# Gate and up groups between the pieces of the last attention division, and other moves in an attention and mixture-of-experts kernel

### What is the reference?

```python
# x: (8, 4096, 1024); 16 heads of 64; 16 experts of width 512, top 2; shared branch of width 1024
q, k, v = x @ Wq, x @ Wk, x @ Wv                       # split into 16 heads of 64
w = softmax(q k^T / sqrt(64))                          # over all 4096 positions, no mask
x1 = layernorm(x + (w v) @ Wo + bo)
xf = x1.reshape(T, 1024)
shared = silu(xf @ Sg) * (xf @ Su) @ Sd
probs = softmax(xf @ Wr)                               # 16 experts
topk_p, topk_i = top_k(probs, 2)
cw[t, topk_i] = topk_p
routed = sum_e cw[:, e] * ((silu(xf @ Wg[e]) * (xf @ Wu[e])) @ Wd[e])
out = layernorm(x1 + routed + shared)
```

### What was edited?

The first four gate and up groups of shared tile 0 are issued between the work on block 27 and the output matmuls of blocks 28 to 31, whose four banks include the two psS banks that the groups use. Their products (`h_mult`) stand between VectorE's steps of block 27 and around the last division; the fourth product is behind the division, and the output matmuls claim the banks behind the products. The tile's transposed rows are loaded earlier, and the buffer `ss` lies elsewhere, clear of what is still in use. ScalarE's exponential of the routing stands behind the fourth SiLU. `ranks` moves behind the down groups of tile 0, `place` behind them too, the inversions move from group 1 of tiles 2 and 3 to group 6 of tile 2 and group 5 of tile 3, with the token lists behind, and the diagonals of a block are written in each of the first 32 expert tiles. In the diff, moved code is shown only where it arrives.

```diff
@@ -166,7 +166,8 @@
         sbt("gap_e", [128, 1024], BF16, sc)
         idxf = sbt("idxf", [128, 4 * NRT], F32, sc)
         tix = sbt("tix", [128, 2 * NRT], U32, sc)
-        sbt("gap_g", [128, 460], BF16, sc)
+        sbt("gap_g", [128, 448], BF16, sc)
+        ss = sbt("ss", [128, 2 * QT], BF16, sc)
         s6 = ExitStack()
         gt = sbt("gt", [128, 2 * NB * 48], F32, s6)
         s6.close()
@@ -186,7 +187,6 @@
         hs = sbt("hs", [128, 8 * QT], BF16, sc)
         sbt("gap_f", [128, 512], BF16, sc)
         hr = sbt("hr", [128, 2 * 4 * TS], BF16, sc)
-        ss = sbt("ss", [128, 2 * QT], BF16, sc)
         sc.close()
         itab = x1tl[:, 0:608].bitcast(F32)
         onr = stg[:, 8 * 1024:16 * 1024]
...
@@ -558,9 +530,9 @@
                 mm.then_inc(*sig("iv", k))
                 freed[b.name] = ("ivv", k)
 
-            def sh_gu(t, c0=None):
+            def sh_gu(t, c0=None, fcs=range(8)):
                 pe.wait_ge(*at("xst%d" % (t % 2), t))
-                for fc in range(8):
+                for fc in fcs:
                     b = gu_bank(("s", t, fc))
                     claim(b.name)
                     if t == 0 and fc == 0:
@@ -576,7 +548,7 @@
                                        xst5[:, t % 2, :, kc, :], start=(kc == 0), stop=(kc == NCH - 1))
                     mm.then_inc(*sig("gu", ("s", t, fc)))
                     freed[b.name] = ("hm", ("s", t, fc))
-                    if t in (2, 3) and fc == 1:
+                    if (t, fc) in ((2, 6), (3, 5)):
                         invert(t - 2)
                     if c0 is not None and fc in AFTER_FC[t]:
                         add_up(c0 + AFTER_FC[t].index(fc))
@@ -665,15 +637,50 @@
                 mm.then_inc(*sig("rank", 0))
                 freed["psMV"] = ("rkv", 0)
 
+
+            TB = [psS[0], psS[1], psMV, psA]
+            freed["psS0"] = ("E", NM - 2)
+            freed["psS1"] = ("E", NM - 1)
+            sh_gu(0, fcs=(0, 1))
+            pe.wait_ge(*at("x1n", 27))
+            claim("V")
+            for c in range(NCH):
+                turn(27, c, x1, V)
+            freed["V"] = ("xtv", 27)
+            sh_gu(0, fcs=(2,))
+            claim("V")
+            for c in range(NCH):
+                route_mm(27, c, x1t, V)
+            freed["V"] = ("lgv", 27)
+            sh_gu(0, fcs=(3,))
+            claim("psS0")
+            claim("psS1")
+            claim("M")
+            claim("V")
+            for b in range(4):
+                blk = 28 + b
+                for hf in range(2):
+                    for k in range(NP):
+                        wo_mm(blk, hf, k, TB[b][:, hf * QT:(hf + 1) * QT])
+            for b in range(4):
+                blk = 28 + b
+                pe.wait_ge(*at("x1n", blk))
+                pe.wait_ge(*at("rad", (blk, 1)))
+                for c in range(NCH):
+                    turn(blk, c, x1l[:, b * 1024:(b + 1) * 1024], TB[b][:, 0:QT])
+                pe.wait_ge(*at("xtv", blk))
+                for c in range(NCH):
+                    route_mm(blk, c, x1tl[:, b * 1024:(b + 1) * 1024], TB[b][:, QT:E2])
+
             freed["psS0"] = ("lgv", 28)
             freed["psS1"] = ("lgv", 29)
             freed["psMV"] = ("lgv", 30)
             freed["psA"] = ("lgv", 31)
             for t in range(4):
-                sh_gu(t)
+                sh_gu(t, fcs=range(4 if t == 0 else 0, 8))
+                sh_dn(t)
                 if t == 0:
                     ranks()
-                sh_dn(t)
             rt_turn(0)
             for i in range(NRT):
                 rt_gu(i)
@@ -708,9 +715,6 @@
                 o = (m % 3) * E2
                 ac.activation(pt[:, o:o + E2], psS[m % 2][:, :], AF.Exp, bias=biasb[:, n % 4:n % 4 + 1],
                               scale=0.125).then_inc(*sig("E", m))
-            ac.wait_ge(*at("lsub", 0))
-            ac.activation(tmp[1][:, :], tmp[0][:, :], AF.Exp).then_inc(*sig("lexp", 0))
-
             def silu(k):
                 g = GU[k]
                 ac.wait_ge(*at("gu", k))
@@ -746,6 +750,9 @@
 
             for t in range(4):
                 for fc in range(8):
+                    if t == 0 and fc == 4:
+                        ac.wait_ge(*at("lsub", 0))
+                        ac.activation(tmp[1][:, :], tmp[0][:, :], AF.Exp).then_inc(*sig("lexp", 0))
                     silu(("s", t, fc))
             x_out(0)
             for i in range(NRT):
@@ -903,15 +910,38 @@
                         bias_rows((n - 8) // 2, rr[:, :])
                     row_add((n - 8) // 2, n % 2, rr, M)
 
+            def h_mult(k):
+                g = GU[k]
+                ve.wait_ge(*at("silu", k))
+                if k[0] == "s":
+                    if k[2] == 0 and k[1] > 4:
+                        ve.wait_ge(*at("cmb", (k[1] - 4) * 8 - 1))
+                    elif k[2] == 0 and k[1] > 0:
+                        ve.wait_ge(*at("dn", ("s", min(k[1], 4) - 1, 3)))
+                    dst = hs[:, k[2] * QT:(k[2] + 1) * QT]
+                else:
+                    if k[2] == 0 and k[1] > 1:
+                        ve.wait_ge(*at("dn", ("r", k[1] - 2, 1)))
+                    h = (k[1] % 2) * 4 * TS + k[2] * 2 * TS
+                    dst = hr[:, h:h + 2 * TS]
+                ve.tensor_tensor(dst, psS[g % 2][:, QT:E2], ss[:, (SS[k] % 2) * QT:(SS[k] % 2 + 1) * QT],
+                                 ALU.mult).then_inc(*sig("hm", k))
+
             TB = [psS[0], psS[1], psMV, psA]
             take_values(NN - 1)
             row_stats(27, rr, 0)
+            h_mult(("s", 0, 0))
             row_norm(27, rr[:, :], 0, x1[:, :])
+            bias_rows(28, rrt[:, 0:1024])
+            h_mult(("s", 0, 1))
             turned(27, x1t[:, :], V)
+            bias_rows(29, rrt[:, 1024:2048])
             logits(27, V)
-            for b in range(4):
+            h_mult(("s", 0, 2))
+            for b in (2, 3):
                 bias_rows(28 + b, rrt[:, b * 1024:(b + 1) * 1024])
             divide(NN - 1)
+            h_mult(("s", 0, 3))
 
             def last_rows(b, part):
                 blk = 28 + b
...
@@ -1164,52 +1177,42 @@
                            bst[:, (c % 2) * 12:(c % 2) * 12 + 12].rearrange("p (a b) -> p a b", b=6)).then_inc(
                                *sig("ba2", c))
 
-            def diagonals():
-
-                ve.wait_ge(*at("slot", 1))
-                for blk in range(NB):
-                    for k in range(2):
-                        op = ve.tensor_scalar(dgs[:, (blk * 2 + k) * 128:(blk * 2 + k + 1) * 128], cid[:, :],
-                                              (c1, c2)[k][:, blk:blk + 1], None, ALU.mult)
-                op.then_inc(*sig("dgs", 0))
+            def diagonals(blk):
+
+                for k in range(2):
+                    op = ve.tensor_scalar(dgs[:, (blk * 2 + k) * 128:(blk * 2 + k + 1) * 128], cid[:, :],
+                                          (c1, c2)[k][:, blk:blk + 1], None, ALU.mult)
+                if blk == NB - 1:
+                    op.then_inc(*sig("dgs", 0))
 
             parts = choose()
             next(parts)
-            for fc in range(8):
-                if fc < 7:
-                    next(parts, None)
-                if fc == 6:
-                    for _ in parts:
-                        pass
+            for fc in range(4, 8):
+                next(parts)
                 h_mult(("s", 0, fc))
-            parts = place()
-            for _ in range(4):
-                next(parts)
             for b4 in range(4):
+                next(parts, None)
                 shared_out(0, b4, 0)
-                next(parts, None)
             for _ in parts:
                 pass
-            parts = chain(invert(), one_hot(0))
+            parts = chain(place(), invert(), one_hot(0))
             for t in range(1, 4):
                 for fc in range(8):
-                    if t == 2 and fc == 0:
+                    if (t, fc) in ((2, 5), (3, 4)):
                         for _ in parts:
                             pass
                     h_mult(("s", t, fc))
-                    if t == 2 and fc == 2:
+                    if (t, fc) == (2, 7):
                         tokens(0)
                         parts = one_hot(1)
-                    if t == 3 and fc == 0:
-                        for _ in parts:
-                            pass
-                    if t == 3 and fc == 2:
+                    if (t, fc) == (3, 6):
                         tokens(1)
                     next(parts, None)
                 for b4 in range(4):
                     shared_out(t, b4, 0)
                     next(parts, None)
-            diagonals()
+            ve.wait_ge(*at("slot", 1))
+            ve.wait_ge(*at("tix", 0))
             x_out(0)
             for i in range(NRT):
                 h_mult(("r", i, 0))
@@ -1218,6 +1221,8 @@
                     x_out(i + 1)
                 if i > 0:
                     y_out(i - 1)
+                if i < NB:
```

(20 more changed lines are left out.)

### What did one profiled run look like?

One profiled execution on the slowest core, in us unless ns is written; L12 is line 12 of the kernel. 1 busy time (PEld: TensorE's weight loads), 2 busy tenths in 40 slices (PEclk: granted clock), 3 DMA queues, 4 the chain that ended last, 5 costly groups with the idle time before them and its releaser, 6 DMA issues.

```text
span 3399.6 us, 53246 instructions; the slowest of 8 cores (3389.9 to 3399.6 us)
## 1 busy us (share of the span) xinstructions
PE 3243.4 (95%) x17031; PEld 1342.5 (39%) x17280; DVE 1287.1 (38%) x1493; ACT 2339.1 (69%) x2399; POOL 596.9 (18%) x846
## 2 busy tenths in 40 slices
PE   7999999999999999999999999999798999999998
PEld 3442222332333333333323333332344777777443
DVE  2331333343444434343433434343564222222343
ACT  1118999999999999999999999999201222222222
POOL 3331101111110101111011100100001333333344
PEclk9999999999999999999999999999899999999999
DMA  6222132233334324234324311132334465656675
GB/s 91 38 38 38 32 62 50 60 77 71 63 69 75 60 62 91 57 63 81 63 58 77 78 43 27 44 72 60 125 112 149 153 205 183 188 152 202 206 240 186
DMA packets 113124, 322.96 MB, mean 95 GB/s; under 512 B 19744, under 2 KB 37408, under 8 KB 101600
## 3 DMA queue, kind: packets, MB, share of 16 engines
q0 software_dynamic: 61856, 193.55, 27.4%
q1 hardware_dynamic: 51008, 125.98, 10.7%
HBM read 439.29 MB, written 117.18 MB: 164 GB/s over the span
## 4 chain that ended last, share of the span: by engine, by line
PE 89%; issue 3%; ACT 3%; DVE 2%; DMA 1%; POOL 1%; another core or an unknown queue 0%; ACTq 0%; DVEq 0%; POOLq 0%
PE psS L368 20%; PE psA L381 19%; PE psA L383 12%; PE psS L627 5%; PE psS L632 5%; PE psS L569 3%; PE psMV L350 3%; PE psS L574 3%; ACT pt L709 3%; PE psMV L646 2%; PE psA L646 2%; PE psMV L393 2%; PE psS L323 2%; PE psS L338 1%; PE psS L609 1%
## 5 line engine op out<-in xcount | busy, mean ns | idle before, releaser
L709 ACT ACTIVATE pt<-psS,biasb 128x1024 bf16<-128x1024 f32 x2048 | 2074.1, 1164 | 51.9 <-PE psS L370 44.5
L368 PE MATMUL psS<-qs,kt 64*128 64x512 bf16 x2048 | 779.2, 381 | 57.7 <-ACT pt L709 1.6
L381 PE MATMUL psA<-pt,va 128*65 128x512 bf16 x2048 | 828.4, 405 | 2.8 <-DVE astg L823 2.4
L370 PE MATMUL psS<-qs,kt 64*128 64x512 bf16 x2048 | 792.6, 387 | 0.0
L383 PE MATMUL psA<-pt,va 128*65 128x512 bf16 x2048 | 776.8, 379 | 0.0
L368 PEld LDWEIGHTS psS<-qs,kt 64*128 64x128 bf16 x2048 | 189.4, 93 | 877.5 <-issue 870.5
L720 ACT ACTIVATE ss<-psS 128x512 bf16<-128x512 f32 x158 | 94.2, 597 | 588.5 <-PE psS L632 346.7
L829 DVE RECIPROCAL dn<-dn 64x512 f32<-64x512 f32 x128 | 427.6, 3341 | 5.1 <-DMA dn<-sums 5.1
L381 PEld LDWEIGHTS psA<-pt,va 128*65 128x65 bf16 x2048 | 220.9, 108 | 475.8 <-issue 475.8
L1249 POOL TENSOR_TENSOR sq<-qs 128x512 bf16<-128x512 bf16 x64 | 76.1, 1189 | 939.1 <-DVE qs L806 939.1
L383 PEld LDWEIGHTS psA<-pt,va 128*65 128x65 bf16 x2048 | 227.4, 111 | 0.0
(11 more groups left out here) (205 smaller groups left out, 2967.2 us busy)
## 6 DMA issues: line engine op xcount, KB each, us to landing
moegu<-moew POOLq DMA_DIRECT2D x32, 1024.0 KB, 9.8
ysd<-yst SPq DMA_DIRECT2D x94, 256.0 KB
dn<-sums SPq DMA_DIRECT2D x64, 256.0 KB, 3.5
moedn<-moew POOLq DMA_DIRECT2D x16, 1024.0 KB, 9.7
wq<-wqi POOLq DMA_DIRECT2D x63, 256.0 KB, 4.1
xt<-xti POOLq DMA_DIRECT2D x15, 1024.0 KB, 14.4
rr<-xrow SPq DMA_DIRECT2D x28, 512.0 KB, 4.0
out<-rcf SPq DMA_DIRECT2D x24, 512.0 KB, 4.3
```

Of the source, the lines that this page charges most:

```text
L368: pe.matmul(psS[m % 2][:, 0:QT], kt[0:64, k:k + 128], qs[0:64, q:q + QT], start=True, stop=True)
L370: pe.matmul(psS[m % 2][:, QT:E2], kt[64:128, k:k + 128], qs[64:128, q:q + QT], start=True, stop=True).then_inc(*sig("S", m))
L381: pe.matmul(psA[0:65, 0:QT], va[:, v:v + 65], pt[:, o:o + QT], start=(j == 0), stop=(j == NJ - 1))
L709: ac.activation(pt[:, o:o + E2], psS[m % 2][:, :], AF.Exp, bias=biasb[:, n % 4:n % 4 + 1], scale=0.125).then_inc(*sig("E", m))
```

### How fast was the old version?

| | before |
|---|---|
| time, median of 3 executions | 3401.36 us |
| profiled execution, slowest core's time | 3401.17 us |
| its span in the profile | 3399.6 us |
| spans of the eight cores | 3389.9 to 3399.6 us |
| TensorE busy | 3243.4 us, 95% |
| VectorE busy | 1287.1 us, 38% |
| ScalarE busy | 2339.1 us, 69% |
| TensorE busy from 2350 to 2450 us | 74.54 us, mean granted clock 0.85 |
| TensorE busy from 2620 to 2640 us | 8.24 us of 20, mean granted clock 0.66 |
| TensorE busy from 2640 to 2660 us | 18.45 us of 20, mean granted clock 1.00 |

### What happened to the run time?

The edit saved 0.52% of the run time.

The changed kernel takes 3384.86 us against 3401.89 us, medians of six executions each; the ratio is 0.9948 with a 95% interval of 0.9936 to 0.996. The gain was forecast as 22.5 us.

The account below looks back on a forecast made before the run. TensorE waiting in turn for VectorE was taken to bound the stretch from attention's last query tile to the first expert tiles; elsewhere TensorE is busy. 10 + 2 + 12 - 1.5, about 22.5 us off 3401.4 us, gave 3379 us, range 3370 to 3391.

Parts of the forecast that it names:

- third term: In front of the expert tiles: without the diagonals in one go, most of TensorE's 11.76 us wait and slow matmuls go; 12 us gained.
- way to no gain: First expert tile: gathers queue past the last down groups, it waits 15 us or more, output matmuls run slow; 3404 us.
- first term: At attention's last division: four groups move ahead, 13.8 us leave the later stretch, 4 us are charged back; 10 us gained.
- second term: At the ranks: the 3.8 us wait for the routing mask goes, about 2 us for the last down bank comes; 2 us gained.
- charge of 1.5 us: At the sixth group of tile 2: placing, inverting and one-hots start later and are drained in one go; 1.5 us lost.

### Why the range held and the size did not

The prediction was a sum of 10 us for four gate and up groups, 2 us for the ranks and 12 us for the diagonals, less 1.5 us. The time fell inside the range; the gain was 17 us where 22.5 us were forecast. The step that failed is the third term, and it alone makes the shortfall. The first two terms were off too, by 2 us each and in opposite directions, so that their sum (12 us forecast, 12.2 us measured) held by luck.

**The main cause of the measured outcome.** Of the 17.5 us by which the first expert matmul came forward (242.8 to 225.3 us behind the last attention matmul, mean of eight cores), 12.2 us were won by the gate and up groups, the ranks and the bias additions before the down groups of shared tile 1, and 6.8 us in front of the expert tiles, where VectorE no longer writes the diagonals in one go; 1.5 us were lost in down groups. With the diagonals put back in one go that start went back by 10.1 us, with the four groups put back by 7.3 us, with ranks and placing put back by 10.2 us. These add up to more than 17.5 us, since the parts lean on one another: of the 12.2 us at the down groups of tile 1, 5.6 us are left without the four groups, 1.6 us without the later ranks and placing, and 10.1 us without the early bias additions.

**The third term, 12 us forecast, 6.8 us measured.** I had said that only 1.4 us of the 11.76 us wait would stay and that the first expert matmuls would run at the full clock. So 10.4 us of the forecast were wait and 1.7 us clock. What stayed was a wait of 1.5 to 7.7 us over the cores, 7.7 us on the slowest, where the sixteen matmuls took 3.57 us as before. The clock gave almost nothing back: the first 32 expert matmuls took 5.9 us before, 5.5 us in the changed kernel (means of eight cores) and 3.65 us once the copy stood ahead of the addition. VectorE's last addition of shared rows waited 3.9 to 7.8 us for a store, and its copy of the first expert tile stood behind; on core 3 an earlier addition was late too, for a reason that no run shows, and with it TensorE's last down group, by 2.76 us. The store took 17.2 us to land instead of 2.6 us, because the expert gathers, tied to an inversion that the diff moves later, now run under the last down groups. Two single edits show it from both ends: with the copy put ahead of that addition the first expert matmul came 4.3 us earlier and core 1 waited 1.06 us; with the 3 MB of weights of the third expert tile, and its rows behind them, gathered later, and VectorE's order untouched, it came 4.1 us earlier and the stores landed in 3.7 us instead of 14.0 us. The way to no gain that I had named, gathers running past the down groups, was near the cause, but I had looked for late rows, and it was the small stores beside them that came late.

The Trainium skill, DMA: Bandwidth & Descriptors, section "Queues, rings and completion order", says that each transfer engine takes turns between the queues that have work for it, a packet at a time. The trace agrees in so far as the stores' own queue, with 9.9% of the engines' time, was slowed by work on GpSimd's queue with 87.8%; in what order the packets went no run here shows.

**The first term, 10 us forecast.** About 8 us were measured. 13.8 us left the later stretch, as forecast. The output matmuls ended 5.1 us later, where I had charged 4, though the items I had named are more than that: 3 us for the division, 0.7 us for the fourth product and about 1.5 us for seven output matmuls (a group of sixteen takes 3.45 us from start to start at full speed). The first group behind them ran slow for 0.8 us longer, as its second half shows, first before and then in the changed kernel:

```profile
2441.02 2.08 PE L574 MATMUL psS<-xst,shw 128*128 128x512 bf16 x8
```

```profile
2443.16 2.87 PE L546 MATMUL psS<-xst,shw 128*128 128x512 bf16 x8
```

That leaves 7.9 us. Among them is a part that I had not seen at all: the bias additions of two blocks, moved into waits of VectorE in front of the last division, are worth 2.1 us, as the kernel with the additions in one block showed. Without them the groups would have pushed the output matmuls 7 us back and not 5.

**The second term, 2 us forecast, about 4 us measured.** The 3.8 us wait went, and 1.5 us came where I had said about 2. But I had misread the wait: it was not for the routing mask, and it did not go because the first down groups cover the mask. VectorE had the mask (ob) at 2463.3 us, and the ranks started at 2467.3 us without waiting. The wait came behind them, when the second down group needed the bank psMV, which VectorE had still to read the ranks from:

```profile
2478.13 0.69 DVE L1033 TENSOR_TENSOR tmp<-psMV,bas 128x512 f32<-128x512 f32 x1
...
2478.97 5.27 PE L594 MATMUL psMV<-shw,hs 128*128 128x512 bf16 x16 [3.81 <-DVE tmp L1033]
```

It went because the ranks now follow the down groups. What I had left out was the clock: these sixteen down matmuls took 5.27 us instead of 3.62 us, 1.65 us more. And the term was no term of its own. With ranks and placing put back beside the early groups, the ranks waited another 4.6 us for the routing mask, and the down groups of tile 1 came at 125.1 us, only 1.6 us earlier than before the change. That is no more than the 2.1 us of the bias additions. So the groups by themselves would have gained nothing there (worked out from these marks; no run has the groups alone): the work taken from behind the routing had been covering VectorE's choice of experts, and only the ranks' move behind the down groups turns it into time.

**The charge of 1.5 us** for draining VectorE's pieces at the sixth group of tile 2 was not paid there: the distance from the down groups of tile 2 to the last ones is 44.6 us before and after. Instead, 0.8 us were lost in the down groups of tile 1, which went away with ranks and placing put back, and 0.7 us in the last down groups (mean of eight cores; 4.6 us on core 3, 1.3 us on core 2, nothing on the others), which went away with the copy ahead of the addition or the weights later. In three of the other kernels (diagonals in one go, four groups back, ranks and placing back) cores 2 and 3 both lose 5.6 to 7.2 us there. What holds VectorE on these two cores stays open.

**The clock in front of the expert tiles.** In the changed kernel the granted clock of core 1 was 0.50 in the 4 us in which the 7.72 us wait ended, the lower level of 1.2 GHz; with the copy ahead of the addition it stayed at 1.00, 2.4 GHz, across the 1.06 us wait (the columns after the stretch are its length and each engine's busy time with its instructions, then the granted clock, the DMA share and GB/s):

```profile
2608.00:2612.00 4.00, 1.27 (x18) 0.97 (x16) 0.00 (x0) 1.02 (x1) 1.70 (x2) 1.00 1.05 343
2612.00:2616.00 4.00, 0.00 (x0) 0.00 (x0) 1.08 (x1) 0.00 (x0) 0.20 (x1) 0.55 0.97 291
2616.00:2620.00 4.00, 3.01 (x15) 2.18 (x16) 0.74 (x2) 0.00 (x0) 0.00 (x0) 0.50 0.94 251
```

```profile
2608.00:2612.00 4.00, 2.94 (x32) 2.31 (x31) 0.69 (x1) 1.02 (x1) 1.32 (x2) 1.00 0.92 322
2612.00:2616.00 4.00, 4.00 (x39) 3.59 (x37) 1.92 (x2) 0.60 (x1) 0.57 (x1) 1.00 1.06 317
```

The first fence is the changed kernel, the second the one with the copy ahead. TensorE, idle for 7.72 us, came back at half the clock; idle for 1.06 us, it did not. Over the eight cores of the changed kernel the same sixteen matmuls took 1.91 us behind the shortest wait (1.5 us, core 3) and 2.5 to 3.6 us behind waits of 3.0 to 7.7 us. The Trainium skill, TensorE: Matmul & The Clock Gate, Part 1, section "What's actually happening", says that the clock is throttled by default and that activity releases the throttle. The trace agrees: with the matmuls running again, core 1's granted clock rose from 0.50 to 0.67 and 1.00 in the next two stretches of 4 us.

### What carries over to other kernels?

When work is taken out of one engine's order and put into an earlier wait, look at what it had been covering where it stood: here four groups moved forward uncovered the choice of experts, and the gain came only with the second move that let the ranks wait elsewhere. When a stretch moves forward in time, list the transfers that do not move with it, since they will now run beside its stores; a store in a ring of three buffers then holds the engine that fills the ring, and with it everything behind in that engine's order. Put the copy that releases the next stage ahead of an addition that may wait for a buffer. Charge a wait of TensorE that goes or comes with the slow matmuls behind it: here one of 3.8 us cost another 1.65 us, and one of 1.06 us nothing. And read from the program what a row's releaser does: the wait for a bank of the ranks looked like a wait for the mask.

### What did the runs show of the hardware that was not expected?

- Gathers on GpSimd's queue, 5.85 MB in 22 us at 87.8% of the transfer engines' time, stretched the landing of a 512 KB store on SyncE's queue from 2.6 us to 17.2 us (medians of four and of three stores), over six times as long. With 3.5 MB of the gathers asked for later, the stores of another core landed in 3.7 us instead of 14.0 us.
- The sixteen down matmuls behind a wait of 3.81 us took 5.27 us, and sixteen first expert matmuls behind one of 1.06 us took 1.91 us, their full speed. A wait of 3.8 us cost another 1.65 us, over 40% of its own length.
